# An eight-core transformer tower: new instruction orders in both attentions, the start and the quantised feed-forward

**Profile.** The page is one execution under the profiler, slowest core; times in us unless marked ns, Lnnn a source line. Parts: engine busy times, 40 slices in busy tenths (PEclk is TensorE's granted clock), DMA queues, the critical chain, the costliest instruction groups (busy, mean ns, idle before and its releaser), DMA issues.

```text
span 550.6 us, 12003 instructions; the slowest of 8 cores (548.2 to 550.6 us)
## 1 busy us (share of the span) xinstructions
PE 524.5 (95%) x4366; PEld 399.3 (73%) x4366; DVE 366.1 (66%) x1247; ACT 318.5 (58%) x965; POOL 175.0 (32%) x208
## 2 busy tenths in 40 slices
PE   9988888899988999999999999999999999999996
PEld 6876657656554469965897569965897569965896
DVE  4579686265542996379835895379835995389833
ACT  2189453155551488537963688437963688447962
POOL 1334400100000772057223571057223571067200
PEclk9898999999989999999999999999999999999999
DMA  8960000260000405414190406414180406313000
GB/s 251 322 223 3 1 1 1 75 232 2 0 1 4 170 21 190 146 41 141 27 305 9 165 21 202 134 54 130 32 300 7 164 20 209 118 58 125 22 1 20
DMA packets 15640, 54.34 MB, mean 99 GB/s; under 512 B 9681, under 2 KB 10706, under 8 KB 13022
## 3 DMA queue, kind: packets, MB, share of 16 engines
q1 hardware_dynamic: 15259, 52.97, 29.7%
q10 hardware_dynamic: 323, 0.61, 0.3%
HBM read 50.17 MB, written 0.26 MB: 92 GB/s over the span
## 4 chain that ended last, share of the span: by engine, by line
PE 88%; DVE 8%; ACT 1%; issue 1%; POOL 1%; DVEq 0%; POOLq 0%; ACTq 0%
PE lay_proj_ps L848 6%; PE lay_proj_ps L860 6%; PE lay_turn_ps L975 5%; PE lay_val_ps L921 5%; PE lay_score_ps L887 5%; PE lay_pt_ps L901 4%; PE lay_turn_ps L871 4%; PE lay_proj_ps L934 4%; PE lay_acc_ps L934 4%; PE lay_acc_ps L848 4%; PE lay_score_ps L848 3%; PE lay_acc_ps L983 3%; PE lay_proj_ps L975 3%; PE lay_proj_ps L983 3%; PE lay_pt_ps L860 2%; PE lay_score_ps L975 2%
## 5 line engine op out<-in xcount | busy, mean ns | idle before, releaser
L1238 POOL TENSOR_TENSOR lay_rnorm<-lay_rnorm,expo 128x8 f32<-128x8 f32 x48 | 86.0, 1791 | 4.0
L1041 ACT ACTIVATE lay_probs<-lay_probs,lay_neg_max 128x128 f32<-128x128 f32 x192 | 74.4, 395 | 1.7 <-DVE lay_neg_max L1113 1.7
L1113 DVE CUSTOM_DVE_ANT_0 lay_probs<-lay_score_ps,local_mask,lay_rnorm 128x128 f32<-128x128 f32 x192 | 54.8, 347 | 5.4 <-PE lay_score_ps L887 5.4
L1242 POOL TENSOR_TENSOR lay_qk<-lay_qk,lay_rnorm 128x256 f32<-128x256 f32 x48 | 32.6, 678 | 54.5 <-DVE lay_qk L1159 53.3
L1137 DVE TENSOR_REDUCE lay_ssq<-lay_sq 128x8 f32<-128x512 f32 x48 | 32.7, 680 | 17.7 <-ACT lay_sq L1024 17.7
L1252 POOL TENSOR_TENSOR lay_rstd<-lay_var,expo 128x1 f32<-128x1 f32 x12 | 6.6, 550 | 103.4 <-DVE lay_var L1174 103.4
L231 POOL TENSOR_TENSOR tower_norm_rstd<-tower_norm_var,expo 128x2 f32<-128x2 f32 x5 | 4.0, 795 | 109.9 <-DVE tower_norm_var L226 85.2
L1041 ACT ACTIVATION_READ_ACCUMULATOR lay_probs<-lay_probs,lay_neg_max 128x1 f32 x192 | 37.3, 194 | 0.0
L1121 DVE TENSOR_TENSOR lay_probs<-lay_probs,lay_inv_sum 128x512 f32<-128x512 f32 x48 | 33.8, 704 | 1.6
L871 PEld LDWEIGHTS lay_turn_ps<-start_consts,lay_qk 128*128 128x128 f32 x192 | 22.6, 141 | 16.8 <-issue 13.4
L848 PE MATMUL lay_proj_ps<-att,xr 128*128 128x512 f32 x72 | 33.9, 593 | 0.0
(11 more groups left out here) (305 smaller groups left out, 1293.9 us busy)
## 6 DMA issues: line engine op xcount, KB each, us to landing
att<-in_w SPq DMA_DIRECT2D x5, 3072.0 KB, 13.6
w_ff<-in_w_ff SPq DMA_DIRECT2D x6, 2176.0 KB, 9.0
att<-in_w SPq DMA_DIRECT2D x5, 1024.0 KB, 6.6
tower_l<-in_l_w SPq DMA_DIRECT2D x1, 4096.0 KB, 27.7
att<-in_w SPq DMA_DIRECT2D x1, 4096.0 KB, 15.3
lay_v_shift<-lay_v_sb SPq DMA_DIRECT2D x24, 128.0 KB, 2.4
tower_raw<-in_w_quant SPq DMA_DIRECT2D x1, 2240.0 KB, 16.6
tower_spare<-in_l_w SPq DMA_DIRECT2D x1, 1792.0 KB, 9.3
```

Of the source, the lines that this page charges most:

```text
L1041: act.activation(probs[:, b % SLOTS, u, j, :], probs[:, b % SLOTS, u, j, :], ACT.Exp, bias=neg_max[:, b % SLOTS, u, j:j + 1], scale=-1.0, ...
L1113: dve.tensor_tensor_reduce(probs[:, b % SLOTS, u, j, :], score_ps[:, j, u * P:(u + 1) * P], mask[:, t, :], rnorm[:, g, t, head:head + 1], ...
L1238: pool.tensor_tensor(rnorm[:, g, t, :], rnorm[:, g, t, :], expo[:, :], ALU.pow).then_inc(rnorm_ready.sem, 1)
```

**Old kernel.**

- median of 3: 555.73 us (555.42 to 555.97)
- profiled execution, its own time: 552.43 us
- its span, slowest core: 550.6 us
- busy PE, DVE, ACT, POOL: 95%, 66%, 58%, 32%
- start phase: 0 to 24.2 us
- first attention: 24.2 to 60.9 us
- its norm and the quantised feed-forward: 61.0 to 98.4 us
- norm, then second attention (first product to last): 98.4 to 105.3, 105.3 to 167.6 us
- six layers: from 168.6 us

**Computes.**

```python
x = embed_fuse_norm(ids)                       # token table, window features, layer norm
x = x + lora_attention(norm(x))                # "first": 16 heads of 16, weights w + (b a) / 16
x = x + fp4_down(silu(fp4_gate(n)) * fp4_up(n))  # n = norm(x); blocks of 16, E2M1 grid, I = 704
x = x + wide_attention(norm(x))                # "second": 16 heads of 64, biases
for l in range(6):                             # six local-attention layers
    x = layer(l, x)                            # 16 heads of 64, rotary, window 64; GELU feed-forward

def attention(q, k, v, o):                     # the second one, S = 256
    p = softmax(q @ k.T * scale + mask)
    return (p @ v) @ o + b_o
```

**Modification.**

- Second attention: the three lists are written out by hand. Turns, maxima and divisions go by single heads, and projections and output products are placed between them one by one.
- First attention: the same pieces in another order on all four engines. The second set of quantiser scales stands ahead of the maxima, two magnitudes stand ahead of the exponentials, and the output of the first half of the tokens is projected before the last turns.
- Start: low-rank products 0 to 2 move from before the fused features to behind the first variance, and products 3 and 4 from there to behind the second mean, where four fills stood; five fills take the first place, and a third fill joins the two after the first table product. The small product of ones and beta is 64 columns wide instead of one.
- Quantised feed-forward: three fills instead of five ahead of the last turns, both last turns ahead of the last two down products, and the two fills between these gone.

In the diff below the bodies of the second attention's helpers are left out: they lose the loop over the two heads.

```diff
...
-FILLERS, WAITING, MEANING, SCALING = 10, 4, 4, 3
+FILLERS, FEATURES, WAITING, SCALING = 10, 5, 4, 3
...
-        project(0, 0); project(1, 0); scores(0, 0); lora_product(0); project_v(); project(0, 1); turn_probs(0); project(1, 1)
-        turn_probs(1); turn_probs(2); scores(1, 0); lora_product(1); turn_probs(3); turn_probs(4); scores(1, 1); turn_probs(5)
-        turn_probs(6); turn_probs(7); values(0, 0); spread_sums(0); turn_probs(8); turn_probs(9); values(1, 0); turn_probs(10)
-        turn_probs(11); spread_sums(1); values(1, 1); project_out(0); project_out(1)
+        project(0, 0); project(1, 0); lora_product(0); scores(0, 0); project_v(); project(0, 1); project(1, 1); scores(1, 0)
+        turn_probs(0); turn_probs(1); lora_product(1); turn_probs(2); turn_probs(3); scores(1, 1); turn_probs(4); values(0, 0)
+        turn_probs(5); turn_probs(6); spread_sums(0); turn_probs(7); project_out(0); turn_probs(8); turn_probs(9); values(1, 0)
+        turn_probs(10); turn_probs(11); spread_sums(1); values(1, 1); project_out(1)
...
-        keep_qk(0, 0); keep_qk(1, 0); exps(0, 0); exps(0, 1); magnitude(0); keep_v(); exps(0, 2); keep_qk(0, 1); keep_probs_t(0)
-        exps(0, 3); keep_probs_t(1); magnitude(1); keep_qk(1, 1); keep_probs_t(2); exps(1, 0); magnitude(2); keep_probs_t(3)
-        exps(1, 1); keep_probs_t(4); keep_probs_t(5); exps(1, 2); keep_probs_t(6); keep_probs_t(7); keep_out(0); exps(1, 3)
+        keep_qk(0, 0); keep_qk(1, 0); magnitude(0); magnitude(1); exps(0, 0); exps(0, 1); keep_qk(0, 1); exps(0, 2); keep_v()
+        keep_qk(1, 1); exps(0, 3); magnitude(2); keep_probs_t(0); keep_probs_t(1); exps(1, 0); keep_probs_t(2); keep_probs_t(3)
+        exps(1, 1); keep_probs_t(4); keep_out(0); keep_probs_t(5); keep_probs_t(6); exps(1, 2); keep_probs_t(7); exps(1, 3)
...
-        lora_v(); scales(0); maxima(0, 0); maxima(0, 1); scales(1); maxima(0, 2); maxima(0, 3); lora_sum(0); scales(2); levels(0)
-        maxima(1, 0); maxima(1, 1); levels(1); levels(2); maxima(1, 2); maxima(1, 3); lora_sum(1); invert(0); scales(3); divide(0)
-        invert(1); levels(3); divide(1); levels(4); attend(0); attend(1)
+        lora_v(); scales(0); scales(1); maxima(0, 0); maxima(0, 1); maxima(0, 2); levels(0); maxima(0, 3); scales(2); lora_sum(0)
+        maxima(1, 0); lora_sum(1); maxima(1, 1); levels(1); scales(3); invert(0); maxima(1, 2); divide(0); maxima(1, 3); levels(2)
+        invert(1); levels(3); attend(0); divide(1); levels(4); attend(1)
...
-        scaling(0); scaling(1); unscale(0); unscale(1); unscale(2); scaling(2); scaling(3); unscale(3); unscale(4)
+        scaling(0); scaling(1); scaling(2); scaling(3); unscale(0); unscale(1); unscale(2); unscale(3); unscale(4)
...
-    beside = [[2], [3, (0, 1)], [4, (1, 1)], [5], [6], [7], [], []]
-    order = [0, 1, (0, 0), (1, 0)] + [x for slot in beside for x in slot]
+    order = [0, 1, (0, 0), (1, 0), 2, 3, (0, 1), 4, (1, 1), 5, 6, 7]
...
-        def project(x):
+        def project(n):
+            x = order[n]
...
-        def turn_probs(p):
-            for j in range(2):
...
+        def turn_probs(p, j):
+            pe.wait_ge(divided, 2 * p + j + 1)
+            wait(pe, pt_kept, 2 * p + j - 1)
+            if p == 0:
...
-        project(0)
-        project(1)
-        scores(0)
-        project((0, 0))
-        project((1, 0))
-        for p in range(pairs):
-            if p + 1 < pairs:
-                scores(p + 1)
-            for x in beside[p]:
-                project(x)
-            turn_probs(p)
-            if p >= 1:
-                project_out(p - 1)
-            values(p)
-        project_out(pairs - 1)
+        begin(pe, after)
+        project(0); project(1); project(2); scores(0); project(3); project(4); scores(1); turn_probs(0, 0); project(5); project(6)
+        turn_probs(0, 1); turn_probs(1, 0); project(7); scores(2); values(0); project(8); project(9); turn_probs(1, 1)
+        turn_probs(2, 0); scores(3); turn_probs(2, 1); project(10); values(1); scores(4); turn_probs(3, 0); project(11); values(2)
+        scores(5); project_out(0); turn_probs(3, 1); turn_probs(4, 0); scores(6); values(3); project_out(1); turn_probs(4, 1)
+        turn_probs(5, 0); project_out(2); turn_probs(5, 1); values(4); scores(7); values(5); turn_probs(6, 0); turn_probs(6, 1)
+        project_out(3); project_out(4); turn_probs(7, 0); values(6); turn_probs(7, 1); project_out(5); values(7); project_out(6)
+        project_out(7)
...
-        exps(0, 0)
-        exps(0, 1)
-        for p in range(pairs):
-            if p + 1 < pairs:
-                exps(p + 1, 0)
-            keep_probs_t(p, 0)
-            keep_probs_t(p, 1)
-            if p + 1 < pairs:
-                exps(p + 1, 1)
-            keep_out(p)
+        begin(act, after)
+        exps(0, 0); exps(0, 1); keep_probs_t(0, 0); exps(1, 0); keep_probs_t(0, 1); exps(1, 1); keep_probs_t(1, 0); exps(2, 0)
+        keep_out(0); exps(2, 1); keep_probs_t(1, 1); exps(3, 0); keep_probs_t(2, 0); keep_out(1); exps(3, 1); exps(4, 0)
+        keep_probs_t(2, 1); exps(4, 1); keep_probs_t(3, 0); keep_out(2); keep_probs_t(3, 1); exps(5, 0); exps(5, 1)
+        keep_probs_t(4, 0); exps(6, 0); keep_probs_t(4, 1); keep_out(3); exps(6, 1); keep_probs_t(5, 0); keep_probs_t(5, 1)
+        keep_out(4); exps(7, 0); keep_probs_t(6, 0); keep_probs_t(6, 1); keep_out(5); exps(7, 1); keep_out(6); keep_probs_t(7, 0)
+        keep_probs_t(7, 1); keep_out(7)
-        def keep(x):
+        def keep(n):
+            x = order[n]
...
-        def maxima(p):
+        def maxima(p, j):
-            wait(dve, pt_full, 2 * (p - RING + 1))
-            for j in range(2):
-                for t in range(QT):
...
-        def divide(p):
-            for j in range(2):
-                dve.wait_ge(exp_done, 4 * p + 2 * j + 2)
...
-        keep(0)
-        keep(1)
-        maxima(0)
-        keep((0, 0))
-        keep((1, 0))
-        for p in range(pairs):
-            if p + 1 < pairs:
-                maxima(p + 1)
-            divide(p)
-            for x in beside[p]:
-                keep(x)
...
+            wait(dve, pt_full, (2 * (p - RING) + j + 1) * (p >= RING))
+            for t in range(QT):
...
+        def divide(p, j):
+            dve.wait_ge(exp_done, 4 * p + 2 * j + 2)
...
+        begin(dve, after)
+        keep(0); maxima(0, 0); keep(1); maxima(0, 1); divide(0, 0); keep(2); keep(3); keep(4); divide(0, 1); maxima(1, 0)
+        maxima(1, 1); keep(5); divide(1, 0); keep(6); keep(7); maxima(2, 0); divide(1, 1); divide(2, 0); maxima(2, 1)
+        divide(2, 1); keep(8); maxima(3, 0); divide(3, 0); maxima(3, 1); keep(9); maxima(4, 0); maxima(4, 1); divide(3, 1)
+        divide(4, 0); keep(10); maxima(5, 0); maxima(5, 1); divide(4, 1); keep(11); divide(5, 0); maxima(6, 0); divide(5, 1)
+        maxima(6, 1); divide(6, 0); divide(6, 1); maxima(7, 0); maxima(7, 1); divide(7, 0); divide(7, 1); attend()
...
-        fill(2)
+        fill(3)
...
-            mm = pe.matmul(small_ps[:, 0, D:D + 1], ones[:, :], beta[:, k:k + 1], start=(k == 0), stop=(k == KD - 1))
+            mm = pe.matmul(small_ps[:, 0, D:D + VAR_COLS], ones[:, :], beta[:, k:k + 1].broadcast_to([P, VAR_COLS]), start=(k == 0), stop=(k == KD - 1))
-        fill(1, out_ps[:, 0, 0:P])
-        lora.products(pe, [0, 1, 2])
+        fill(FEATURES, out_ps[:, 0, 0:P])
         pe.wait_ge(table_kept, 1)
...
         first.variance(pe)
-        pe.wait_ge(gained, KD)
-        lora.products(pe, [3, 4])
+        lora.products(pe, [0, 1, 2])
         first.spread(pe)
         fill(SCALING)
...
         second.mean(pe)
-        fill(MEANING)
+        lora.products(pe, [3, 4])
...
-        fill(x_ps[:, 1, D:2 * D], 5)
+        fill(x_ps[:, 1, D:2 * D], 3)
         turn_h(1, 0)
+        turn_h(1, 1)
         down(1, 0)
-        turn_h(1, 1)
-        fill(gu_ps[:, 0, 0:S], 2)
         down(1, 1)
```

More of the change, by code:

```diff
@@ L573, in _ @@
     def _(pe):
-        begin(pe, after)
-        def project(x):
+        def project(n):
+            x = order[n]
             if x in bank_free:
@@ L598, in scores @@
             mm.then_inc(score_full, 1)
-        def turn_probs(p):
-            for j in range(2):
[L602 to L606, removed]
-                    for t in range(QT):
-                        mm = pe.transpose(pt_ps[:, j, kt * S + t * P:kt * S + (t + 1) * P], probs[:, p % RING, j, t, kt * P:(kt + 1) * P], ident[:, :])
-                mm.then_inc(pt_full, 1)
+        def turn_probs(p, j):
+            pe.wait_ge(divided, 2 * p + j + 1)
+            wait(pe, pt_kept, 2 * p + j - 1)
+            if p == 0:
+                pe.wait_ge(proj_kept, 4)
+            for kt in range(QT):
+                for t in range(QT):
+                    mm = pe.transpose(pt_ps[:, j, kt * S + t * P:kt * S + (t + 1) * P], probs[:, p % RING, j, t, kt * P:(kt + 1) * P], ident[:, :])
+            mm.then_inc(pt_full, 1)
         def values(p):
@@ L627, in project_out @@
             mm.then_inc(out_used, 1)
```

(60 more changed lines are left out.)

**Forecast.** TensorE was taken to bound the kernel, at 95% of the span, but with waits for other engines. Terms 6.2 + 2.5 + 1.2 + 0.1 = 10.0 us took 555.7 to 545.7; with a little kept back, 546.2 us, range 542.5 to 551.0.

**After the run.** New time over old: 0.9763, so faster.

The change made the kernel faster: ratio 0.9763 with a 95% interval of 0.973 to 0.9795, some 13 us. The two undisturbed executions took 540.67 and 542.39 us, against 552.29 to 555.97 us before; in the other four of the six, as in most executions of the experiments, some cores ran at a lower clock (median of all six 563.64 us), so what follows compares undisturbed executions and cores whose mean granted clock is over 0.975. The profiled execution took 542.39 us at a span of 540.6 (before 552.43 at 550.6).

What follows compares the result with a forecast made beforehand.

Steps and rivals of the forecast that it cites:

- the second attention: Second attention: spreading projections, late output products and single heads' turns over TensorE's gaps takes 6.2 us off.
- 9.7 us: Second attention: of 62.4 us, 52.7 are TensorE work; 9.7 are softmax waits and a lower clock, 3.5 kept.
- The lower clock at the stage's end: Second attention, two last pairs with no projection beside them: counted with the softmax waits in the 9.7 us, not sized alone.
- The fear that the three engines' lists block one another: Second attention: second head's maxima wait behind the first's division; eight pairs at 1.5 us more give 558 us; slower 0.04.
- The start: Start phase: the moved low-rank products give nothing to 0.2 us off, taken as 0.1.
- The first figure: Start: the low-rank products ahead of the first spread get shorter by about 1 us.
- those ahead of the second variance outlast the fills: Start: low-rank products now ahead of the second variance last about 0.8 us longer than the fills.
- The first attention: First attention, VectorE the bottleneck between about 31 and 50 us: last maxima and what follows come earlier, 2.5 us off.
- VectorE's idle time: First attention: VectorE stood idle 2.86 us before the first maxima; the second set of scales fills that gap.
- The feed-forward: Quantised feed-forward: fewer fills, less the earlier turn's wait for the second quantised half, together 1.2 us off.
- Fewer fills: Feed-forward: two of five fills fewer give 0.9 us; two more of that length go before the last down product.
- the last turn, moved ahead of the down products: Feed-forward: the earlier turn must wait for the second quantised half; this wait is netted into the 1.2 us off.

**Why the prediction was wrong.**

The forecast was faster, 546.2 us with a range from 542.5 to 551.0. The time of the undisturbed executions, 541.5 in the middle, lies just under it. The direction and the main mechanism were right. Four sizes were off, and the time from which they were taken off hid a fifth. On the mean core the four stages gave 11.2 us where the forecast had 10.0. That these lie so close is partly luck, as the gain of one stage was put much too high and those of the other three too low.

- **The main cause was the second attention**, as forecast: TensorE waited for the chain from scores over maxima, exponentials and division to the turns, and the new order fills these waits with projections and output products. The stage went from 63.1 to 54.9 us on the mean core, and with its new lists alone the cores took 8.0 us less (542.2 against 550.25 us). The forecast counted 9.7 us there beyond TensorE's own products, kept 3.5 of them for the start, the end and new waits, and took off 6.2. This term was mis-sized: TensorE's products there come to 52.7 us at full clock and the sum into h to 0.9, so of the 54.85 us measured only some 1.2 are left for waits. The lower clock at the stage's end, which the forecast named beside the waits, is a small part: with fills that held it up the old order took 62.1 us, as did the one core of the kernel before whose clock had held by itself. The fear that the three engines' lists block one another, at 1.5 us a pair, did not come true, as all eight pairs together have no more than those 1.2 us of waits. Putting both heads of a pair together again cost just 1.1 us.
- **The start was put at 0.1 us, and is worth more.** In the profiles the mean core began the first attention 1.0 us earlier than before. With the old start put back the median span of the cores at full clock was 538.95 us instead of 537.55, so 1.4 more. The forecast had the low-rank products ahead of the first norm's spread get about 1 us shorter, and those ahead of the second variance outlast the fills they replace by 0.8. The first figure fits the profiled core, in which the old ones took 2.01 us at half clock and the new ones 1.06, but in a core at full clock the old ones took 1.08. The second does not come true either: from the second mean to the second variance it is 2.2 us in both kernels. So moving the products gives nothing by itself, and a core of either kernel whose clock held began the first attention at 21.1 to 22.5 us in the two profiles. What the forecast put at nothing is the clock: with the old start 13 of 32 cores fell to 1.2 GHz between 12 and 20 us and began the next stage 2 to 4 us late, and with the new one none of 24 did.
- **The first attention was put at 2.5 us and gave 0.2 on the mean.** Two cores took 34.7 us instead of 36.8 and so had 2.1 of it. In the others VectorE's idle time, which the forecast counted as gain, had been hiding two things. The quantiser's weights land up to 1.85 us after VectorE first asks for them. And TensorE's clock falls in this stage in five cores of eight, which costs 1.4 us in a core that did not wait for weights (36.1 us). Before, it fell in all eight, and cost nothing that shows, as VectorE alone set the length while it lasted. With fills in TensorE's waits it fell in none, and all cores but the one with the latest weights took 35.2 to 35.5 us.
- **The feed-forward was put at 1.2 us and gave 1.7.** Fewer fills were to give 1.8 us, and the last turn, moved ahead of the down products, to take some 0.6 back by its wait for the second quantised half. Both came so: that wait is 0.57 us. What the forecast left out is a wait of 0.47 us that goes away: a down product stood behind ScalarE's copy of the first turned half, and that copy is now made in the time of the wait and the turn. This rests on the traces, as no run changed the feed-forward alone.
- **The time that the 10 us were taken from was not that of the trace.** The forecast started from 555.7 us but read its pieces in an execution of 552.43 us, whose slowest core spanned 550.6 us. Both profiled executions took 1.8 us more than their longest span, so 555.7 us stands for a slowest core near 554 us (an estimate from these numbers). In thirteen later executions of the kernel before, the slowest core at full clock spanned 550.3 to 553.7 us. After the change the slowest cores of the two undisturbed executions spanned 538.9 and 540.6 us, 1.4 and 3.1 over the median core, where 554 us would be some 4 over it before. So the slowest core stands out less, which a sum over one core's pieces does not tell. How the worst cores of the kernel before came about was not traced. One core of a version of it with fills in the second attention began the first attention at 25.7 us, took 38.4 instead of 36.8 there, and spanned 552.6.

By the Trainium skill, page "TensorE: Matmul & The Clock Gate", section "What's actually happening", the monitor that gates the clock runs freely and does not start anew with the kernel. The profiles are in keeping with it: with the old start put back, four cores of one execution fell in the start and four did not. The page's two levels, 1.2 and 2.4 GHz, are the granted clocks of 0.50 and 1.00 in these traces.

What is left open: which piece of the new start holds the clock (the wider small product, the five fills more ahead of the fused features, or the new places of the low-rank products) was not separated. Neither was, in the second attention, what the projections, the output products and the scores further ahead give each. The new order of the first attention was not tried without the rest.

**What to carry to other kernels.**

Where a tensor engine waits on a softmax chain that repeats, add up its own work at full clock first. Here nearly all the rest (8.3 of 9.7 us) was got back by putting independent products (later projections, earlier output products, further scores) between a score and its turn, and their places gave 7.2 us against 1.1 for the finer grain. Compare stage by stage in all cores rather than spans of the slowest one: an undisturbed stage repeated here to 0.05 us, so disturbances stand out. An idle gap of an engine may be what absorbs a late transfer, or another engine's slow stretch, without harm. Look in every core at what arrives just before the gap ends, and at what the other engines do meanwhile, before counting the gap as gain.

**What the runs showed of the hardware.**

- In the first attention of the new kernel TensorE had two waits of 1.0 to 1.2 us with work between, and in some cores a third ahead of them. The granted clock fell about there in five cores, and held at full level in three with the same two waits. In the start it fell in a stretch where the engine counted as busy for 3.90 to 4.00 us of every 4. A high busy share does not show that the clock will hold.
- A fall in one stage can go with none in the next: with the old start put back, three of the four cores that had fallen in the start kept full clock in the first attention and took 34.7 us there, while three of the four that had not fallen did fall there and took 36.1 to 36.4 us. The first three still came out of the first attention later, at 59.8 to 61.0 us against 58.0 to 58.4. The fourth core with an early fall fell again and came out at 63.2 us, and the one that fell in neither stage at 57.1 us.
